# Layer 0's source rows fetched during the pass over all nodes

**Profile.** One profiled execution on the slowest core, in us unless ns is written; L12 is line 12 of the kernel. 1 busy time (PEld: TensorE's weight loads), 2 busy tenths in 40 slices (PEclk: granted clock), 3 DMA queues, 4 the chain that ended last, 5 costly groups with the idle time before them and its releaser, 6 DMA issues. The chain is left out here.

```text
span 3668.9 us, 37603 instructions
## 1 busy us (share of the span) xinstructions
PE 2917.4 (80%) x11517; PEld 1972.5 (54%) x11517; DVE 2047.4 (56%) x4835; ACT 988.8 (27%) x1795; POOL 1986.7 (54%) x2034
## 2 busy tenths in 40 slices
PE   5685999999999948868495747897997899999421
PEld 4463566555555536646384425786663555666211
DVE  8875666666667213587635963654462541255365
ACT  0051222222222202344231112232432332232221
POOL 1505666777776357655681238743666641033586
PEclk9896999999999978877676558898998999999755
DMA  4000000110000022222451237664656765244453
GB/s 137 2 2 23 17 21 20 23 23 21 20 21 17 14 68 77 74 59 73 115 118 28 67 102 213 185 184 135 165 144 195 215 179 129 68 119 123 118 125 89
DMA packets 303166, 323.59 MB, mean 88 GB/s; under 512 B 99697, under 2 KB 254360, under 8 KB 302378
## 3 DMA queue, kind: packets, MB, share of 16 engines
q0 software_dynamic: 117120, 115.20, 13.0%
q1 hardware_dynamic: 111832, 124.56, 12.6%
q10 hardware_dynamic: 74060, 81.94, 7.5%
HBM read 197.20 MB, written 123.30 MB: 87 GB/s over the span
## 5 line engine op out<-in xcount | busy, mean ns | idle before, releaser
L55 PE MATMUL l_ring<-l_owT,k_W 128*128 128x500 f32 x640 | 274.9, 588 | 11.1 <-DVE l_owT L2238 11.1
L308 PE MATMUL dense_ring<-dense_g,k_W 128*128 128x500 f32 x640 | 271.5, 582 | 0.0
L2224 DVE TENSOR_TENSOR_SCAN l_agg<-l_seg,l_carry,l_ring 128x500 f32<-128x500 bf16 x140 | 167.0, 1240 | 151.1 <-PE l_ring L2065 141.8
L2065 PE MATMUL l_ring<-k_ident,l_ms 125*128 125x125 f32 x560 | 87.6, 312 | 192.4 <-DVE l_ms L2211 188.6
L1986 POOL DMA_INDIRECT l_ow<-X,l_io x160 | 201.2, 1257 | 50.7 <-issue 35.4
L55 PEld LDWEIGHTS l_ring<-l_owT,k_W 128*128 128x128 f32 x640 | 121.4, 192 | 151.2 <-issue 138.7
L374 ACT ACTIVATE dense_g<-dense_ring,k_b 128x500 f32<-128x500 f32 x160 | 108.1, 676 | 344.3 <-PE dense_ring L308 344.2
L2148 ACT ACTIVATE l_owT<-l_ring 128x500 f32<-128x500 f32 x180 | 94.7, 584 | 383.8 <-PE l_ring L2053 377.2
L308 PEld LDWEIGHTS dense_ring<-dense_g,k_W 128*128 128x128 f32 x640 | 121.6, 190 | 139.0 <-issue 138.0
L2065 PEld LDWEIGHTS l_ring<-k_ident,l_ms 125*128 125x128 f32 x560 | 74.8, 163 | 211.4 <-DVE l_ms L2211 198.6
L2053 PE MATMUL l_ring<-k_ident,l_ow 125*128 125x125 f32 x880 | 122.2, 289 | 79.8 <-DMA l_ow<-X,l_io 77.1
(11 more groups left out here) (450 smaller groups left out, 7277.2 us busy)
## 6 DMA issues: line engine op xcount, KB each, us to landing
X<-l_y ACTq DMA_DIRECT2D x40, 448.0 KB
H<-l_y ACTq DMA_DIRECT2D x40, 448.0 KB
l_ow<-H SPq DMA_DIRECT2D x40, 448.0 KB
G<-l_y ACTq DMA_DIRECT2D x20, 896.0 KB
l_ow<-G SPq DMA_DIRECT2D x20, 896.0 KB
l_own<-X SPq DMA_DIRECT2D x20, 448.0 KB
X2s<-l_ow SPq DMA_DIRECT2D x20, 448.0 KB
l_res<-X2s SPq DMA_DIRECT2D x20, 448.0 KB
```

Source lines behind the costliest of these rows:

```text
L55: mm = e.matmul(out, w[:, k, m * P:(m + 1) * P], xT[:, k, :], start=first and k == 0, stop=last and k == blocks - 1)
L308: mm = e.matmul(ring[:, slot[n], 0:C], wt[:, k, m * P:(m + 1) * P], xin[:, k, :], start=k == 0, stop=k == nb - 1)
L2065: mm = e.transpose(bank((n, "m", b))[:, j * R:(j + 1) * R], rows(ms[q % 3], n)[:, j, b * P:(b + 1) * P], K["ident"][0:R, 0:R])
L2224: e.tensor_tensor_scan(a[:, b, :], sg[:, c * C:(c + 1) * C], bank((n, "m", b))[:, 0:C], carry[:, b:b + 1], ALU.mult, ALU.add).then_inc(s_e ...
```

**Old kernel.**

| | before |
|---|---|
| median of three runs | 3675.96 us |
| profiled execution | 3670.75 us, span 3668.9 us |
| TensorE (PE) busy | 2917.4 us, 80% |
| VectorE (DVE) busy | 2047.4 us, 56% |
| ScalarE (ACT) busy | 988.8 us, 27% |
| GpSimd (POOL) busy | 1986.7 us, 54% |
| granted clock, mean | 0.862 |

**Computes.**

```python
q = (x @ Wq + bq).reshape(N, H, C)
k = (x @ Wk + bk).reshape(N, H, C)
v = (x @ Wv + bv).reshape(N, H, C)
alpha = jnp.einsum('ehc,ehc->eh', q[dst], k[src]) * scale
a = jnp.exp(alpha - m[dst])                  # m: segment max over dst
a = a / (segment_sum(a, dst)[dst] + 1e-16)
agg = segment_sum(a[:, :, None] * v[src], dst)
out = agg.reshape(N, D) + (x @ Wskip + bskip)
out = layernorm(gelu(out))
...
x = _layernorm(x + layer0(x, edge_index))    # then layers 1, 2, 3 likewise
```

**Modification.** The tiles V and ow (two groups of target rows) are allocated ahead of both stages. Each of the 20 turns of the node pass fetches two columns of source rows (AHEAD = 2) into xe, and the SyncE queue copies xe into its columns of V. The last two turns of the pass fetch target groups 0 and 1 into ow. In layer 0's score turns TensorE transposes the source rows out of V, VectorE later writes the values over them, and only target groups 2 to 9 are still fetched there.

```diff
 def dense(nc, K, A, S, N, V, ow):
+        AHEAD = TILES // chunks
+        idxe, idxo, xe = sb("idxe", [R, AHEAD], U32), sb("idxo", [R, J], U32), sb("xe", [R, AHEAD, D])
...
         @block.sync
+            def turn(t, f0, f1, b1, b2, fin):
+                if b1:
+                    wait(e, s_src, t * (16 * AHEAD) + 16 * AHEAD)
+                    e.dma_start(V[:, bass.ds(t * AHEAD, AHEAD), :], xe[:]).then_inc(s_kept, 16)
+            turns(e, turn)
+            e.wait_ge(s_kept, 16 * chunks)
             e.wait_ge(s_st, 16 * J * chunks)
+            e.wait_ge(s_dst, 32 * J)
...
         @block.gpsimd     (in turn, behind xb1, ahead of ln_pool of L6 and L3)
+                if b1:
+                    before(e, s_kept, t * 16)
+                    e.tensor_copy(idxe[:], K["srcU0"][:, bass.ds(t * AHEAD, AHEAD)]).then_inc(s_ie, 1)
+                    wait(e, s_ie, t + 1)
+                    for c in range(AHEAD):
+                        e.indirect_dma_start(xe[:, c, :], None, A["x"],
+                                             bass.IndirectOffsetOnAxis(ap=idxe[:, c:c + 1], axis=0)).then_inc(s_src, 16)
+                if isinstance(t, int) and t >= chunks:
+                    n = t - chunks
+                    if n:
+                        e.wait_ge(s_dst, 16 * J)
+                    e.tensor_copy(idxo[:], K["dstU0"][:, n * J:(n + 1) * J]).then_inc(s_io, 1)
+                    e.wait_ge(s_io, n + 1)
+                    for j in range(J):
+                        e.indirect_dma_start(ow[n][:, j, :], None, A["x"],
+                                             bass.IndirectOffsetOnAxis(ap=idxo[:, j:j + 1], axis=0)).then_inc(s_dst, 16)
...
 def layers01(nc, K, A, S, V, ow):
...
         @block.gpsimd
-                if s is not None:
+                if s is not None and s >= half:
                     q = score_use(s)
-                    if q >= 3:
-                        e.wait_ge(s_Tm, q - 2)
+                    e.wait_ge(s_Tm, q - 2)
...
-                    fetch(A["x"] if s < half else S["X1"], K["srcU0" if s < half else "m1s"], s % half, im[q % 3],
-                          ms[q % 3], s_im[q % 3], score_nth(q), s_ms[q % 3])
-                if s is not None:
-                    if s >= 2:
-                        e.wait_ge(s_Tm, score_use(s - 2) + 1)
+                    fetch(S["X1"], K["m1s"], s % half, im[q % 3], ms[q % 3], s_im[q % 3], score_nth(q), s_ms[q % 3])
+                if s is not None and s >= 2:
+                    e.wait_ge(s_Tm, score_use(s - 2) + 1)
                     if s < half:
-                        fetch(A["x"], K["dstU0"], s, ie[s % 2], ow[s % 2], s_ie[s % 2], s // 2 + 1, s_ow[s % 2])
+                        fetch(A["x"], K["dstU0"], s, ie[s % 2], ow[s % 2], s_ie[s % 2], s // 2, s_ow[s % 2])
...
         @block.tensor
-                    e.wait_ge(s_ms[q % 3], 16 * J * score_nth(q))
-                    turned((s, "m", 0), ms[q % 3], 0)
-                    turned((s, "m", 1), ms[q % 3], 1)
-                    e.wait_ge((s_ow if s < half else s_x1)[s % 2], fetched[s])
+                    if s >= half:
+                        e.wait_ge(s_ms[q % 3], 16 * J * score_nth(q))
+                    there = V[:, s * J:(s + 1) * J, :] if s < half else ms[q % 3]
+                    turned((s, "m", 0), there, 0)
+                    turned((s, "m", 1), there, 1)
+                    if s >= 2:
+                        e.wait_ge((s_ow if s < half else s_x1)[s % 2], fetched[s])
```

More of the change, by code:

```diff
@@ L215, in weights_there, with dense @@
     e.wait_ge(W["s_mat"], 16 * len(mats))
-def dense(nc, K, A, S, N):
+def dense(nc, K, A, S, N, V, ow):
     chunks = N // C
@@ L235, in dense @@
         s_ix, s_is, s_ip, s_sp, s_sel = (sem(n) for n in ("s_ix", "s_is", "s_ip", "s_sp", "s_sel"))
+        AHEAD = TILES // chunks
+        idxe, idxo, xe = sb("idxe", [R, AHEAD], U32), sb("idxo", [R, J], U32), sb("xe", [R, AHEAD, D])
+        s_kept, s_ie, s_src, s_io, s_dst = (sem(n) for n in ("s_kept", "s_ie", "s_src", "s_io", "s_dst"))
         def flat(t):
@@ L1079, in move, with layers01 @@
     e.dma_start(out[CUT:R], rows[CUT:R]).then_inc(s, 16)
-def layers01(nc, K, A, S):
+def layers01(nc, K, A, S, V, ow):
     E = K["E"]
@@ L1118, in layers01 @@
     stored = [32 * (r // YS + 1) for r in range(ROWS)]
-    fetched = [(s % half // 2 + 1) * (16 * J if s < half else 32) for s in range(2 * half)]
+    fetched = [s // 2 * (16 * J) if s < half else (s % half // 2 + 1) * 32 for s in range(2 * half)]
     def pe_uses(k):
@@ L1165, in layers01 @@
         y = [sb(f"y{i}", [R, J, D]) for i in range(YS)]
-        v, ow = sb("v", [R, J, D]), [sb(f"ow{i}", [R, J, D]) for i in range(2)]
+        v = sb("v", [R, J, D])
         ea = [v[:, :, i * 64:(i + 1) * 64] for i in range(2)]
@@ L1171, in layers01 @@
         eaT = [sb(f"eaT{i}", [64, C]) for i in range(2)]
-        V = sb("V", [R, TILES, D])
         im, ie = ([sb(f"{n}{i}", [R, J], U32) for i in range(w)] for n, w in (("im", 3), ("ie", 2)))
@@ L1218, in score_nth @@
         def score_nth(q):
-            return sum(1 for s in range(2 * half) if score_use(s) <= q and score_use(s) % 3 == q % 3)
+            first = q - q % (2 * half)
+            return sum(1 for c in range(first, q + 1) if c % 3 == q % 3)
         def own_there(e, r):
@@ L1287, in _ @@
                             e.wait_ge(s_st[i], max(stored[c] for c in range(2 * half) if c % YS == i))
-                    fetch(A["x"] if s < half else S["X1"], K["srcU0" if s < half else "m1s"], s % half, im[q % 3],
-                          ms[q % 3], s_im[q % 3], score_nth(q), s_ms[q % 3])
-                if s is not None:
-                    if s >= 2:
-                        e.wait_ge(s_Tm, score_use(s - 2) + 1)
+                    fetch(S["X1"], K["m1s"], s % half, im[q % 3], ms[q % 3], s_im[q % 3], score_nth(q), s_ms[q % 3])
+                if s is not None and s >= 2:
+                    e.wait_ge(s_Tm, score_use(s - 2) + 1)
                     if s < half:
-                        fetch(A["x"], K["dstU0"], s, ie[s % 2], ow[s % 2], s_ie[s % 2], s // 2 + 1, s_ow[s % 2])
+                        fetch(A["x"], K["dstU0"], s, ie[s % 2], ow[s % 2], s_ie[s % 2], s // 2, s_ow[s % 2])
                     else:
                         e.wait_ge(s_free, 2 * half)
-                        fetch(A["edge_attr_64"], K["ordU"], s % half, ie[s % 2], ea[s % 2], s_ie[s % 2], s // 2 + 1,
+                        fetch(A["edge_attr_64"], K["ordU"], s % half, ie[s % 2], ea[s % 2], s_ie[s % 2], s // 2,
                               s_ea[s % 2])
@@ L2351, in build @@
             att_weights(nc, K, W)
-        dense(nc, K, A, S, N - 2 * E)
-        layers01(nc, K, A, S)
+        with ExitStack() as held:
+            sb = scopes(nc, held, "h")[0]
+            V, ow = sb("V", [R, TILES, D]), [sb(f"ow{i}", [R, J, D]) for i in range(2)]
+            dense(nc, K, A, S, N - 2 * E, V, ow)
+            layers01(nc, K, A, S, V, ow)
         layers23(nc, K, A, S)
```

**Effect.** The kernel now needs 1.5% less time.

| | before | changed |
|---|---|---|
| median of the runs taken together | 3674.76 us (4 runs) | 3621.73 us (4 runs, 3612.47 to 3629.99) |
| ratio | 1 | 0.9848 (95% interval 0.982 to 0.9876) |
| profiled execution's span | 3668.9 us | 3610.6 us |
| TensorE busy | 2917.4 us | 2883.3 us |
| GpSimd busy | 1986.7 us | 1978.8 us |

The kernel became 1.5% faster, 56 us by the ratio (3676 x 0.0152). That is inside the range, near its fast end: 15 us under the 3637 us forecast.

What follows compares the result with a forecast made beforehand. GpSimd's fetch issue was taken to bound layer 0's score turns: 39 us of waits, less 5 returning, plus 5 for clock and head, less 3 in the node pass, gave 36 to 40 us less: 3637 us, range 3618 to 3656.

Steps and rivals of the forecast that it cites:

- The main cause: Layer 0's score turns: GpSimd's queue sets the pace, twelve indirect fetches a turn, 18 us, some 23 us with its other work.
- The waits: Layer 0's score turns: most of TensorE's 39 us of waits for fetched rows goes, some 5 us come back as other waits.
- The head: Start of layer 0's score stage: both operands are there once VectorE's constants come, worth a few us mostly within the 39.
- The clock: TensorE in layer 0's score stage: a higher granted clock, put together with the stage's start at 5 us gained.
- The node pass: Pass over all nodes: about 5 us more GpSimd work a turn, norms 2 us later, absorbed by VectorE's waits; some 3 us lost.
- The feared end: Pass over all nodes: GpSimd's delay accumulates, 20 turns each grow by 2.5 us, taking back 50 us, ending at about 3688 us.

**Why the prediction was right, and which term was too small.**

**The main cause.** GpSimd issues an indirect fetch every 1.52 us, and in layer 0's score stage its queue held TensorE up. Twelve fetches (18.2 us), the small operations between them and 1.7 us of waiting for VectorE made a turn of 24.8 us, in which TensorE was busy 20.9 us (83.43 us in four turns) and otherwise mostly waited for target rows that were issued late (24.4 of its 30.3 us of idle time between the first product and the first softmax step). The change takes 48 fetches out, and the turn falls to 20.6 us, 19.0 of them busy on TensorE. That this is the cause is shown: with four fetches a turn put back for eight of the ten groups, whose rows nobody reads, the kernel took 3641.36 us where the changed one took 3621.73 us; with additions of about the same length in their place and no DMA, 3656.07 us, some of it because GpSimd's additions also held VectorE up; with idle fetches for all ten groups 3661.47 us, within 10 us of the time before by the ratio.

**The waits: right in their sum.** It was forecast that the turn would fall from 25 to about 20 us and that TensorE's 39 us of waits for fetched rows would go, less 5 us that come back. The score stage fell from 246.6 to 200.8 us, 45.8 us, and TensorE's idle time in it (length less busy time) from 53.4 to 21.6 us, 31.8 us against the 34 forecast. Of these, 18.3 us lie in the turns and 13.5 in the head, the stretch between the node pass and the first product of scores.

**The head: too small, and for another reason.** The prediction called it worth a few us, mostly within the 39, because TensorE would find both operands there. The head fell from 37.0 to 20.9 us; 12.1 us of the 39 had lain in it, so this did not upset the sum. But the reason was incomplete: this stage's queue is full from its first fetch, and 16 fetches that used to stand at its start moved every later one forward. With the sources' idle fetches back in the other eight groups' turns, the stage still took 27.1 us less than before (219.5 for 246.6); when groups 0 and 1 got their four each too, only 12.1 us less, and the head was still short (21.6 us). So the 16 fetches ahead are worth 27 us, 1.7 us each, and the 32 in the turns 18.7 us, 0.6 us each, since there TensorE's own turn soon becomes the limit. Half of these 32 put back cost 7.0 us. The worth depends on the order: with the sources out, the eight target fetches alone cost 2.3 us of stage.

**The clock: too small.** This is the term of the sum that was mis-sized: head and clock together were put at 5 us. The same 843 matmul records of the stage took 193.2 us of TensorE before and 179.2 after, 14 us less, at a granted clock of 0.87 before and 0.96 after in the turns. The two levels are 1.2 and 2.4 GHz, and TensorE gets the lower one more often where it stands idle more. For the same 796 records of the turns it was idle 30.3 us at a mean clock of 0.87 before; with idle fetches in all groups 33.5 us at 0.88, with additions in eight groups 26.4 at 0.90, with idle fetches in those eight 23.4 at 0.91, with half of those 17.6 at 0.94; after the change 12.0 at 0.96. So shorter waits pay twice. The Trainium skill, "TensorE: Matmul & The Clock Gate", Part 1, says that the gate follows how busy the array has been; these rows agree. Idle 31.8 and busy 14.0 us make the 45.8.

**The node pass: right in kind, 3 us too dear.** The fetches moved into the pass over all nodes were put at 3 us. Their 50 us of added GpSimd work cost nothing that the trace shows: 891.5 us against 891.0. The reason given, that VectorE waits there for TensorE anyway, holds, though the wait that took its place is longer than the 2 us of delay forecast: VectorE's 100.8 us of waiting for TensorE fell to 0.6 us, and 75.6 us of waiting for GpSimd's norm term, 5.4 us a time, came up in its place. That wait for TensorE is used up now; whether more work on GpSimd would cost time there was not run. The feared end, a node pass that grows by 2.5 us a turn, did not come.

**What stays open.** The ratio says 56 us, with an interval of 46 to 66 us; the stage explains 45.8. So part of the measured gain is nothing that the prediction named. In the profiles, the stage behind the softmax was 8.8 us shorter after the change (185.0 for 193.8), at a clock of 0.81 for 0.78, and another 3.6 us lie ahead of the node pass, in code that is the same. The profiled execution of the changed kernel was also the fastest of its four, 9 us under their median. It would be tempting to call the 8.8 us a gift of the higher clock in the score turns. The runs don't settle it. With the eight target fetches back in the stage, whose score turns had a clock of 0.96, the stage behind the softmax took 186.3 us, which fits. But with half of the idle fetches (0.94) it took 195.6 us, more than before the change, with those of eight groups (0.91) 189.9, with additions in eight groups (0.90) 191.2, and with idle fetches in all groups (0.88) 188.2. The code there is the same in all of these. Variation between executions is the likelier reading, but it was not tested.

**What to carry to other kernels.**

Where one engine's queue is full from the start of a stage, an operation moved ahead of the stage can be worth its full time (here 1.7 us for a fetch of 1.52 us and its share of the index copies), and one moved out of the steady turns only until the next engine's turn is the longer (here 0.6 us): count the two apart. Put the moved work where the engines behind it already wait for something else, and read that slack per turn first (here nearly 7 us a turn of VectorE's waiting took up two fetches and a copy). To learn if an engine's time or its data sets the pace, put the work back with nobody waiting for the result.

**What the runs showed of the hardware.**

While GpSimd added float32 tiles of 125 x 1024 (6.39 us for three), VectorE's scaling of 80 x 125 elements took 5.30 us, and its twin right behind, with GpSimd done, 0.21 us; two reductions of the same tiles just before took 0.27 and 0.28 us beside the additions. Indirect fetches in the same place of the queue did not do this: there the operation took 0.51 us at most, and the head stayed at 21 us. The Trainium skill, "SBUF — State Buffer", section "SBUF: two separate sides", says that a port pair shared by the two engines is an exclusive lock: a VectorE operation in a mode that uses both ports, or with two inputs in SBUF, and a GpSimd operation block each other for the whole instruction. The blocking agrees; that this scaling ran in such a mode no trace here shows. And it lasted longer than one instruction: an addition took 2.34 us (median), and the 5.30 us end only with the last of the three. So idle arithmetic on GpSimd is not a neutral filler for VectorE, and of the 33 us that this kernel lost, 5 us are the head's, which the fetches that it stood for don't cost.

An indirect fetch of 125 rows keeps GpSimd 1.21 us (median; single ones in the score stage up to 2.3 us), and the next begins 0.30 us later, in all kernels of this study, whoever waits for it.
